# The tile table, the group normalisation and the shared expert of a joint retention and routing block, reordered, with the next stage's first loads issued inside it

## The diff under test

The group normalisation (`measure_o`, `centre_o`) is cut into smaller steps that are put between the tiles, and the woven shared pieces move ahead of the routing on VectorE. The shared units from the third on get two sets of gate banks, two down banks and two hidden tiles, and TensorE runs the gate pieces of a unit ahead of the down pieces of the one before. `place_tiles` is cut into four parts that stand behind units 4 and 5 on VectorE. The first eight entry loads and the first four row gathers move from the expert block into the end of the joint block, ahead of the stores of the last six tiles; the stores of the last two are awaited in the expert block.

```diff
+ROWS1, LISTS1 = 4, 8
...
-        self.hT = pg.sb(ctx, f"s{layer}_hT", [P, self.n, UNIT])
+        hT = pg.sb(ctx, f"s{layer}_hT", [P, (1, 2)[layer], self.n, UNIT])
+        self.hT = hT
...
-        return ((5, 5), (5, 5)) if u < self.lean else ((5, 6), (5, 6))
+        return ((5, 5), (5, 5)) if u < self.lean else (((5, 0)[u % 2], (6, 1)[u % 2]), (3, 7))
...
                 if self.layer and u:
-                    pe.wait_ge(self.summed, 2 * u + 1 if u <= self.lean else 2 * u)
+                    if u <= self.lean:
+                        pe.wait_ge(self.summed, 2 * u + 1)
+                    else:
+                        pe.wait_ge(self.multiplied, (u - 1) * n)
             elif c == 1 and lean:
                 pe.wait_ge(self.multiplied, u * n + 1)
+            elif c == 1 and self.layer:
+                if u > self.lean:
+                    pe.wait_ge(self.multiplied, (u - 1) * n)
...
+            if self.layer and not lean and u > self.lean:
+                pe.wait_ge(self.summed, 2 * u + t)
...
+            if self.layer and u:
+                act.wait_ge(self.multiplied, (u - 1) * self.n + piece + 1)
...
-            if piece == 0:
+            if piece == 0 and self.layer == 0:
                 v.wait_ge(self.downed, 2 * u + 1)
-            nc.vector.tensor_tensor(self.hT[0:w, piece, :], self.silu[0:w, piece % 2, :],
+            elif piece == 0 and u >= 2:
+                v.wait_ge(self.downed, 2 * u - 1)
+            nc.vector.tensor_tensor(self.hT_of(u)[0:w, piece, :], self.silu[0:w, piece % 2, :],
...
+    def entries_landed(self, eng, j):
+        eng.wait_ge(self.entries_in[j % LISTS1], 16 * (j // LISTS1 + 1))
+
+    def load_entries(self, sp, j):
+        if j >= LISTS1:
+            self.entries_landed(sp, j - LISTS1)
+        begin = sp.value_load(self.pg.tile_begin[0:1, j:j + 1], min_val=0, max_val=E1 * T + (UNUSED1 - 1) * P)
+        sp.dma_start(self.entries[:, j, :], self.dram["list1"][bass.ds(begin, P), :]).then_inc(self.entries_in[j % LISTS1], 16)
+
+    def gather(self, pool, j):
+        self.entries_landed(pool, j)
+        self.pg.nc.gpsimd.indirect_dma_start(
+            out=self.rows[j % ROWS1], out_offset=None, in_=self.dram["rows"],
+            in_offset=bass.IndirectOffsetOnAxis(ap=self.entries[:, j, 0:1], axis=0),
+            bounds_check=T - 1, oob_is_err=False).then_inc(self.rows_in[j % ROWS1], 16)
 
...
-                def load_entries(j):
...
-                for j in range(2 * LISTS):
-                    if j == LISTS:
-                        for i in range(E1):
-                            sp.dma_start(down_t[:, i, :], dram["down1"][i].rearrange("p c n -> p (c n)")
-                                         ).then_inc(down_in[i], 16)
-                    load_entries(j)
+                for i in range(E1):
+                    sp.dma_start(down_t[:, i, :], dram["down1"][i].rearrange("p c n -> p (c n)")).then_inc(down_in[i], 16)
+                for j in range(LISTS, 2 * LISTS):
+                    weights.load_entries(sp, j)
...
+                    pool.wait_ge(row_turned, j - ROWS + 1)
+                    weights.gather(pool, j)
...
-                for j in range(ROWS + LAG - 1):
+                for j in range(ROWS, ROWS + LAG - 1):
                     gather(j)
+                pool.wait_ge(weights.last_x_stored, 32)
...
-        LAST_TURNS = (0, 1, 3, 7)
+        LAST_TURNS = (4, 0, 1, 7)
...
-                        sp.dma_start(dram["out"][n * P:(n + 1) * P, :], x[:, n, :]).then_inc(x_stored, 16)
+                        stored = first_x_stored if n < ROWS1 else experts.last_x_stored if n >= NT - 2 else x_stored
+                        sp.dma_start(dram["out"][n * P:(n + 1) * P, :], x[:, n, :]).then_inc(stored, 16)
...
-                store_x(range(2, NT))
-                for i in range(TB):
-                    sp.wait_ge(row_stored[i], 16 * B)
-                sp.wait_ge(x_stored, 16 * NT)
+                store_x(range(2, NT - 6))
+                sp.wait_ge(tiles_ready, 1)
+                sp.wait_ge(scattered, 16 * K * NT)
+                for j in range(LISTS1):
+                    experts.load_entries(sp, j)
+                store_x(range(NT - 6, NT))
+                sp.wait_ge(x_stored, 16 * (NT - ROWS1 - 2))
...
+                for i in range(TB):
+                    pool.wait_ge(row_stored[i], 16 * B)
+                pool.wait_ge(first_x_stored, 16 * ROWS1)
+                for j in range(ROWS1):
+                    experts.gather(pool, j)
...
-                    for n in range(TB):
+                def measure_o(b, tiles):
+
+                    for n in tiles:
                         last = nc.vector.bn_stats(g_stats[:, n, :], o[:, TB * b + n, :])
                     link(last)
+
+                def vary_o(b):
+                    four = slice(TB * b, TB * b + TB)
                     for n in range(TB):
                         last = nc.vector.bn_aggr(g_mv[:, TB * b + n, :], g_stats[:, n, :])
                     link(last)
                     link(nc.vector.tensor_scalar(g_var[:, four], g_mv[:, four, 1], GN_EPS, None, ALU.add))
                     nc.vector.tensor_copy(g_tmp[:, four], g_var[:, four]).then_inc(g_var_ready, 1)
 
-                def centre_o(b):
+                def invert_o(b):
                     four = slice(TB * b, TB * b + TB)
                     v.wait_ge(g_sd_ready, b + 1)
                     rsqrt_steps(nc, link, g_rs[:, four], g_var[:, four], g_sd[:, four], g_tmp[:, four])
-                    for n in range(TB * b, TB * b + TB):
+
+                def centre_o(tiles):
+                    for n in tiles:
...
-                def place_tiles():
...
+                def place_tiles(part):
...
+                    if part == 0:
+                        v.wait_ge(counted, 1)
+
...
+                    if part == 1:
+                        link(nc.vector.tensor_tensor(after[:], start.unsqueeze(2).to_broadcast([P, N_TILES1, E]), all_ends,
+                                                     ALU.is_ge))
+                        link(nc.vector.tensor_reduce(te[:], after[:], AX.X, ALU.add))
...
+                    if part == 2:
+                        link(nc.vector.tensor_tensor(after[:], after[:], all_ends, ALU.mult))
+                        link(nc.vector.tensor_reduce(begin[:], after[:], AX.X, ALU.max))
...
+                    if part == 3:
+                        for i in range(2):
+
...
+                        nc.vector.tensor_copy(pg.tile_begin[:], begin[:]).then_inc(tiles_ready, 1)
...
-                    if n in (0, 2, 6):
-                        measure_o((0, 2, 6).index(n) + 1)
-                    if n in (1, 3, 7):
-                        centre_o((1, 3, 7).index(n) + 1)
+                    if n > WOVEN * TB:
+                        piece(woven_piece(n - 1))
+                    if n == 0:
+                        measure_o(1, range(TB))
+                        vary_o(1)
+                    if n == 1:
+                        invert_o(1)
+                        centre_o(range(4, 6))
+                    if n == 2:
+                        centre_o(range(6, 8))
+                        measure_o(2, range(2))
+                    if n == 3:
+                        measure_o(2, range(2, TB))
+                        vary_o(2)
                     if n == 4:
+                        vary(0)
+                        invert_o(2)
+                        centre_o(range(8, 10))
+                    if n == 5:
+                        normalise(0)
+                    if n == 6:
+                        centre_o(range(10, 12))
+                        measure_o(3, range(2))
                         nc.vector.memset(before[:, TB, :], 0.0)
+                    if n == 7:
+                        measure_o(3, range(2, TB))
+                        vary_o(3)
                         for t in range(NT):
                             nc.vector.tensor_copy(entries[:, t, :, 0], pg.const[:, C_TOK + t:C_TOK + t + 1].to_broadcast([P, K]))
-                    if b >= 1 and i == 0:
+                    if n == 8:
+                        invert_o(3)
+                        centre_o(range(12, 13))
+                    if b >= 2 and i == 0:
                         vary(b - 1)
-                    if b >= 2 and i == 0:
                         rank_and_choose(b - 2)
-                    if b >= 1 and i == 1:
+                    if n == 9:
+                        centre_o(range(13, 14))
+                    if b >= 2 and i == 1:
                         normalise(b - 1)
+                    if n == 10:
+                        centre_o(range(14, 16))
                     if b >= 2 and i == 2:
                         slots_of(b - 2)
-                    if n > WOVEN * TB:
-                        piece(woven_piece(n - 1))
-                g = WOVEN * PIECES
...
-                piece(g)
+                gate_piece(WOVEN, 0)
+                gate_piece(WOVEN, 1)
                 slots_of(B - 2)
```

(136 more changed lines are left out.)

26 lines of the change are left out of this document (4 added, 22 removed).

## The computation

```python
    def _L1_xattn_ref(x, k, v, Wh, wg_w, wo_w, gn_gamma, gn_beta):
        ...
        O = jnp.einsum('hst,bthe->bshe', A, V).reshape(b, s, dim)
        mu = O.mean(axis=-1, keepdims=True)
        var = O.var(axis=-1, keepdims=True)
        Y = (O - mu) / jnp.sqrt(var + GN_EPS) * gn_gamma + gn_beta
        W = jax.nn.relu(x @ wg_w)
        return W * Y @ wo_w
    def _L1_ffn_ref(hidden_states, router_w, e_bias, gate_up_proj, down_proj, shared_gate_w, shared_up_w, shared_down_w):
        ...
        scores = jax.nn.sigmoid(x @ router_w.T)
        _, topk_idx = jax.lax.top_k(scores + e_bias[None, :], TOP_K)
        topk_w = jnp.take_along_axis(scores, topk_idx, axis=1)
        ...
        def step(acc, xs):
            gu_w, d_w, c = xs
            gu = x @ gu_w.T
            g, u = jnp.split(gu, 2, axis=1)
            y = jax.nn.silu(g) * u @ d_w.T
            return (acc + c[:, None] * y, None)
        routed, _ = jax.lax.scan(step, jnp.zeros_like(x), (gate_up_proj, down_proj, combine.T))
        shared = jax.nn.silu(x @ shared_gate_w.T) * (x @ shared_up_w.T) @ shared_down_w.T
        return (routed + shared).reshape(orig_shape)
    ...
    x = x + _L1_xattn_ref(_layernorm(x, axis=-1), ctx_2048, ctx_2048, ...)
    x = x + _L1_ffn_ref(_layernorm(x, axis=-1), ...)
```

## Baseline

| what | before |
| --- | --- |
| time, median of 3 (lowest to highest) | 1610.96 us (1609.93 to 1611.17) |
| the profiled execution: its time, its span | 1607.51 us, 1605.3 us |
| TensorE matmul busy | 1334.0 us, 83% of the span |
| VectorE, ScalarE, GpSimd busy | 517.4, 390.2, 644.3 us |
| joint block, tiles: 920.94 to 1079.36 us; last six units to | 1174.55 us |
| first matmul of the expert tiles | 1185.05 us |
| stretch 1211.6 to 1605.3 us (393.7 us): TensorE busy | 381.89 us, clock 0.99 |

### One profiled run, no edit

The page is one execution under the profiler, slowest core; times in us unless marked ns, Lnnn a source line. Parts: engine busy times, 40 slices in busy tenths (PEclk is TensorE's granted clock), DMA queues, the critical chain, the costliest instruction groups (busy, mean ns, idle before and its releaser), DMA issues. The chain is left out here.

```text
span 1605.3 us, 18911 instructions
## 1 busy us (share of the span) xinstructions
PE 1334.0 (83%) x5775; PEld 816.3 (51%) x5775; DVE 517.4 (32%) x1357; ACT 390.2 (24%) x669; POOL 644.3 (40%) x607
## 2 busy tenths in 40 slices
PE   0257999499999999986279989988768999999997
PEld 0136676255454554552244467765434555555553
DVE  7875774011111111110541198656301111111111
ACT  3641331011111111110342212221012333333332
POOL 4230477523333333332442064326213555555553
PEclk9677999799999999999599999998889999999999
DMA  9037420079999999993714011129157665555644
GB/s 366 25 138 293 154 80 8 28 273 372 355 369 376 367 366 369 364 366 103 288 66 170 16 48 66 54 76 245 48 144 142 96 107 99 96 101 93 113 72 59
DMA packets 92607, 279.87 MB, mean 174 GB/s; under 512 B 26956, under 2 KB 29516, under 8 KB 78432
## 3 DMA queue, kind: packets, MB, share of 16 engines
q1 hardware_dynamic: 62032, 224.46, 38.9%
q0 software_dynamic: 30496, 54.43, 18.1%
HBM read 228.37 MB, written 54.74 MB: 176 GB/s over the span
## 5 line engine op out<-in xcount | busy, mean ns | idle before, releaser
L1393 PE MATMUL bank<-e_gate_up,x_res 128*128 x632 | 219.5, 491 | 2.8 <-ACT x_res L1441 2.8
L1359 POOL DMA_INDIRECT out<-x_res,e_entries x79 | 124.3, 1574 | 179.0 <-ACT x_res L1453 104.2
L1168 PE MATMUL bank<-e_gate_up,e_xT 128*64 128x352 f32 x1024 | 159.9, 464 | 0.7 <-ACT e_xT L1210 0.7
L1415 PE MATMUL bank<-e_down,x_res 96*128 x316 | 150.9, 600 | 8.9 <-SPq L1335 7.1
L1393 PEld LDWEIGHTS bank<-e_gate_up,x_res 128*128 128x128 f32 x632 | 114.8, 192 | 67.8 <-issue 5.8
L1123 POOL DMA_INDIRECT total<-e_y,e_targets x64 | 91.8, 1435 | 138.3 <-ACT e_y L1219 128.5
L722 POOL DMA_INDIRECT list<-r_entries,r_slots x96 | 94.6, 986 | 88.8 <-DVE r_entries L945 60.8
L606 PE MATMUL bank<-s_down,s_hT 128*128 128x512 f32 (+2 forms) x256 | 122.7, 621 | 8.9 <-DVE s_hT L624 8.9
L1168 PEld LDWEIGHTS bank<-e_gate_up,e_xT 128*64 128x64 f32 x1024 | 83.5, 138 | 79.3 <-issue 41.8
L1345 POOL DMA_INDIRECT x_res<-rows,e_entries x79 | 82.4, 1043 | 76.8 <-DMA e_entries<-list 46.0
L1242 DVE TENSOR_TENSOR e_h<-e_silu,bank 128x352 f32<-128x352 f32 x32 | 16.7, 522 | 289.8 <-ACT e_silu L1214 289.8
(11 more groups left out here) (280 smaller groups left out, 1948.3 us busy)
## 6 DMA issues: line engine op xcount, KB each, us to landing
e_gate_up<-in_gate_up SPq DMA_DIRECT2D x64, 1408.0 KB, 10.2
e_down<-in_down SPq DMA_DIRECT2D x32, 1024.0 KB, 13.2
e_down_rest<-in_down_rest SPq DMA_DIRECT2D x32, 384.0 KB, 16.9
e_gate_up<-in_gate_up SPq DMA_DIRECT2D x16, 768.0 KB, 15.8
total<-xa_zeros SPq DMA_DIRECT2D x32, 256.0 KB, 3.0
rows<-r_normed SPq DMA_DIRECT2D x32, 256.0 KB, 3.2
e_down<-in_down SPq DMA_DIRECT2D x16, 384.0 KB, 15.8
x_res<-in_x SPq DMA_DIRECT2D x4, 1024.0 KB, 8.7
```

What stands on the lines that cost most here:

```text
L1168: last = nc.tensor.matmul(bank[half][r, 0:W], xT[:, k, r], gate_up[:, i, e, k, half * W:(half + 1) * W], start=(k == 0), stop=(k == KC - 1))
L1359: nc.gpsimd.indirect_dma_start(out=total, out_offset=bass.IndirectOffsetOnAxis(ap=entries[:, j, 0:1], axis=0), in_=y[j % 2], in_offset=Non ...
L1393: last = nc.tensor.matmul(bank[j % 2][:, 0:2 * W], xT[j % 2][:, k, :], gate_up[:, bass.ds(e * (KC * 2 * W) + k * 2 * W, 2 * W)], start=(k ...
L1415: last = nc.tensor.matmul(bank[6 + j % 2][:], hT[0:w, c, :], down[:, bass.ds(e * (NP * D) + c * D, D)], start=(c == 0), stop=(c == NP - 1))
```

## Forecast, written ahead of the run

TensorE was taken to set the time, idling when VectorE's ordered list or the expert block's start holds it. Gains of 11 (table), 4 (hidden-tile waits), 10 (handoff) and 11 us (tiles) sum to 36 us, giving 1575 us, range 1564 to 1588.

## Timing with the edit

The kernel now needs 2.9% less time.

The kernel after took 1563.19 us (median of four runs, 1560.31 to 1567.52), the kernel before 1610.53 us in the same comparison: a ratio of 0.9708, with a 95% interval from 0.9683 to 0.9733, so 47 us less. The profiled execution after took 1560.31 us with a span of 1558.1 us, against 1605.3 us before.

A forecast was written before the change was run, and what follows sets the result against it.

The forecast's parts named there:

- The table and the units: Last shared units: tile table put behind units, about 11 us; hidden-tile waits filled with next gate pieces, 4 us.
- the small waits: Last four units: each waits 0.92 us for its hidden tile; running the next gate pieces in between gains 4 us.
- The handoff: Joint block to expert tiles: entry loads move under the units, first-tile idle shrinks, down-weights wait stays; 10 us.
- The tiles: Joint block's tiles: idle from routing ahead of a shared sum, a slowed piece, normalisation and smaller gaps; 11 us.
- The shared sum behind the routing: Within the tiles' 11 us: routing ahead of a shared sum on VectorE causes 4.38 us idle and a 5.91 us piece.
- The other side: Rival: smaller normalisation steps delay 16 tiles by about 2.4 us each, some 38 us, ending at 1613; slower: chance 0.02.

## Review

### Why the prediction was right in direction and too small

The main cause of the 47 us is that two waits at the end of the joint block no longer hold TensorE in full. The table of expert tiles, 13 us of VectorE work, had left TensorE idle for 9.43 us with a slowed piece behind it; with the table split and the units pipelined, the stretch of the last units fell from 62.1 to 45.05 us, all of it busy. With the split and the pipelining both undone it took 60.9 us, the way from the last routing product to the expert tiles' first down product grew from 71.5 to 87.0 us, and the kernel took 1572.45 us, 9 us more (11 by the ratios). The first entry loads and gathers, issued under the units, are the second: with them put back into the expert block that way grew to 81.5 us, and the time by 4.9 us to 1568.10.

In single traces these two are 15.5 and 10.0 of the 27.6 us gained on that way. The whole times rose by less, and the way itself took 69.2 to 78.5 us in three traces with this tail, so each size is known to several us only. The remaining 19.8 us came from the tiles ahead of it.

- **The table and the units, 11 and 4 us forecast.** The sum of 15 us was near the measured 17.1 us. The forecast gave the table to its being split and the small waits to the pipelining, and that division holds only in one order. With both undone the stretch took 60.9 us; splitting the table alone brought it to 51.7 us (9.2 less), and pipelining on top of that to 45.05 us (6.6 less). But with the whole table behind one unit and the units pipelined, TensorE was busy for 45.10 of 45.10 us: pipelining alone hides the table too, which the forecast didn't see. In the time the 6.6 us didn't show: with the units in series the kernel took 1563.78 against 1563.19 us, with the tiles 3.9 us shorter in the traced execution.
- **The handoff, 10 us forecast.** The size was right in the traces (10.6 us between the two, 10.0 us by putting the loads back), in part by luck, as two errors offset each other. The forecast had the wait for the down weights stay at 7.06 us; it fell to 3.44 us. And the forecast's 10 us had to come from the first tile's idle of 10.36 us, of which 3.49 us stayed, since the early entry loads can't begin before the expert lists have landed: SyncE began them at 1127.11 us, though the table was ready at 1122.2 us, and with 8.02 us of entry loads and 3.98 us of stores behind that it ended later than the units did.
- **The tiles, 11 us forecast. This is the step that failed:** the term was sized too small, and it measured 19.8 us: 9.1 us in the first eight tiles, 5.4 us up to unit 1, 0.2 us up to unit 2 and 5.2 us in the routing products behind that. It was summed from idle gaps of TensorE and missed two things. One is 16 small casts that fill the list entries. They stood where GpSimd was scaling the normalised tiles and took 5.6 us of VectorE there; elsewhere they take 1.2 us. The forecast put 2.87 us of TensorE's idle there down to the normalisation; moving only the casts, in the kernel before, removed that idle with the normalisation left whole and brought the first shared piece 5.0 us earlier. The smaller normalisation steps gave 4.0 us there, which nothing shows to last to the end. The other is the stretch of the last routing products, 33.1 us before and 27.95 us after, with a granted clock of 0.79 before. Counted from unit 2's first piece it took 32.3 and 27.1 us: 3.6 us of that is TensorE's busy time, longer at the lower clock, and 1.6 us is less idle. The old order ran it in 26.0 us in another execution, at a clock of 1.00, and the new order took 25.3 to 27.1 us in seven, at clocks of 0.93 to 0.87. So most of these 5 us belong to one execution's clock. How often it falls there was not settled.
- **The shared sum behind the routing.** The forecast read 4.38 us of idle ahead of unit 1's first piece, and that piece slowed (5.91 us), from routing steps ahead of a shared sum on VectorE. With the pieces put back behind the routing alone, the kernel took 1570.70 us, 7.5 us more, and unit 2 began 12 us later: it was worth more than its idle row. The new normalisation steps, which then stand ahead of the pieces as well, are the likely reason; that was not tried by itself.
- **The other side: smaller normalisation steps delay each tile by 2.4 us on VectorE, and the kernel ends at 1613 us.** It didn't happen: the first eight tiles were 9.1 us shorter, and VectorE's busy time there fell from 72.09 to 63.22 us.

### What to carry to other kernels

Where one engine sets the order of a stretch, look through its rows for an operation that is far longer there than the same operation elsewhere, and not only at the idle gaps of the engine that waits for it. When two edits attack one wait, undo each alone and then both: here, on the way from the last routing product to the first down product, each undone alone cost under 5 us and both together 15.5 us, so neither alone tells what the pair is worth. Compare stretches inside a trace when earlier stages differ by more than the effect, and look at the granted clock of both before a difference is put down to the order of work.

### What the runs showed of the hardware

VectorE's 16 casts of 128x4 took 1.2 us with GpSimd idle and 5.6 us while GpSimd multiplied and added 128x512 tiles in SBUF; the median cast took 164 ns in the first case and 157 ns in the second, and the longest 1260 ns, as long as one GpSimd operation (1.28 us). The Trainium skill, in SBUF — State Buffer, Who interferes with whom, says that a cast can enter a mode that uses two ports, that VectorE shares the second pair of ports with GpSimd, and that whichever of the two issues first holds that pair for its whole instruction while the other waits. The traces agree: single casts stood for the length of a GpSimd operation, and the others were not slowed. That the casts were in such a mode, no run here shows.

GpSimd's last list stores seemed to need long to land: the early entry loads, which wait for them, began 6.4 us after the last was issued in the kernel after, 10.4 us with the table in one piece and 11.8 us with the normalisation in whole batches, each time with the table ready before. The core's DMA engines had other data to move until then. Their busy share was 1.04 from 1115 to 1120 us and 0.03 from 1125 to 1130 us in the kernel after, where the loads began at 1127.11 us; it was still 1.05 from 1125 to 1130 us with the table in one piece (loads at 1130.60 us), and 1.11 from 1130 to 1135 us with the normalisation whole (1137.57 us). With the units in series it was 0.01 from 1120 to 1130 us, and there the loads began 1.0 us behind the table, at 1128.67 us. So the stores seem to land behind the other transfers; no run changed those transfers to show it. The joint block's first product started up to 12.55 us apart between executions, with the stages ahead of it untouched.
